# A state-space scan with its side work reordered, and a softmax attention with two heads packed on the array's rows

### What is the reference?

```python
# layer 2, for each batch; N = 16 states, 256 channels
dA = jnp.exp(dt_t[:, :, None] * A)
h = h * dA + (dt_t * u_t)[:, :, None] * B_t[:, None, :]
y = jnp.einsum('bdn,bn->bd', h, C_t)
...
y = (y + u * D_param) * silu(z)
return x + gate[:, None, :] * (y @ out_proj_w.T)
# layer 3, for each batch; 16 heads of 8
att = jnp.einsum('bnhl,bmhl->bnmh', q, k) + (1.0 - mask) * -1000000.0
att = jax.nn.softmax(att, axis=2)
y = jnp.einsum('bnmh,bmhl->bnhl', att, v)
```

### What does the change do?

In the scan VectorE makes the diagonals of the next batch behind step 2 of a batch instead of step 4; the gate moves from step 2 to 3 and the addition to x from 3 to 4. TensorE's output product and the opening of the new sum move from step 3 to 4, and the held back additions from step 4 (three of them) to 5 (four). The ring of products with C has six buffers instead of five.

In the attention a head's rows are packed to 54 (48 of q and k, 3 of mask, 3 of maxima), and two heads lie on one buffer, one at partition 0, one at partition 64. A product S2 of one head is issued next to a product S1 of the other half of the array's rows. There are three sets of buffers for q and k, loaded a whole batch at a time; the loads from the third batch on are issued by GpSimd, 14 for a batch, and the rows of maxima go alone on SyncE's queue in two transfers instead of three. The hardware loops over batches are unrolled. The first batch is loaded whole before its first product.

```diff
-                RING, HRING, DRING, BANKS = 4, 5, 3, 3
+                RING, HRING, DRING, BANKS = 4, 6, 3, 3
...
                         if b and k == 2:
                             odd_states(b - 1)
                         elif b and k == 3:
+                            pass
+                        elif b and k == 4:
                             output_projection(b - 1)
                             open_sum(b)
-                        elif b and k == 4:
-                            for late in range(t - 4, t - 1):
+                        elif b and k == 5:
+                            for late in range(t - 5, t - 1):
                                 add_up(late)
...
                         scan(t)
-                        if k == 2 and b:
-                            times_silu_z(b - 1)
-                        if k == 4 and b + 1 < B:
+                        if k == 2 and b + 1 < B:
                             diagonals(b + 1)
                         if k == 3 and b:
+                            times_silu_z(b - 1)
+                        if k == 4 and b:
                             into_x(b - 1)
...
-        MASK_AT, MAX_AT = 64, 96
-        KMAX, KEXP = MASK_AT + 3, MAX_AT + 3
+        MASK_AT = 6 * W3
+        MAX_AT = MASK_AT + 3
+        KMAX, KEXP = MAX_AT, MAX_AT + 3
+        GROUPS, GROUP = 2, 64
+        SLOTS = H3 // GROUPS
...
+        AHEAD = 3
...
-                qst = [sb(f"qst{p}", [128, H3, T], bf16, keep3) for p in range(2)]
-                kst = [sb(f"kst{p}", [128, H3, T], bf16, keep3) for p in range(2)]
+                qst = [sb(f"qst{p}", [128, SLOTS, T], bf16, keep3) for p in range(AHEAD)]
+                kst = [sb(f"kst{p}", [128, SLOTS, T], bf16, keep3) for p in range(AHEAD)]
...
+                def load_q(eng, b, done):
+                    p = b % AHEAD
+                    for g in range(GROUPS):
+                        at = g * GROUP
+                        for j, times in ((0, 3), (1, 2), (2, 1)):
+                            src = of_group(q_parts[b, j], g).unsqueeze(0)
+                            eng.dma_start(qst[p][at:at + times * W3, :, :],
+                                          src.to_broadcast([times, W3, SLOTS * T])).then_inc(done, 16)
+                            at += times * W3
...
-                        for j in range(3):
-                            sp.dma_start(qst[p][MAX_AT + j:MAX_AT + j + 1, i * HALF:(i + 1) * HALF, :],
-                                         nmT[i][j * HALF:(j + 1) * HALF, :]).then_inc(s_neg, 16)
...
+                        for g in range(GROUPS):
+                            at = g * GROUP + MAX_AT
+                            sp.dma_start(qst[b % AHEAD][at:at + 3, i * SLOTS // 2:(i + 1) * SLOTS // 2, :],
+                                         nmT[i][g * GROUP:g * GROUP + 3 * FOUR, :]).then_inc(s_neg, 16)
...
+                    def load_set(b):
+                        load_q(pool, b, s_ld[b % AHEAD])
+                        load_k(pool, b, s_ld[b % AHEAD])
+                        load_mask(pool, b, s_ld[b % AHEAD])
+
+                    load_set(2)
+                    for n in "qk":
+                        pool.wait_ge(s_written[1][n], 16 * 3)
+                    for b in range(1, B - 1):
+
+                        pool.wait_ge(s_pv, b * SETS)
+                        copy_v(b + 1, (b + 1) % 2)
+                        if b + 2 < B:
+                            pool.wait_ge(s_s2, b * PAIRS)
+                            load_set(b + 2)
...
+                            if not last_of_all and j == 0:
+                                if b:
+                                    pe.wait_ge(s_ld[(b + 1) % AHEAD], loaded((b + 1) % AHEAD, b + 2))
...
                             for i in range(2):
-                                h = 2 * j + i
+
+                                k, other = 2 * j + i, 2 * j + 1 - i
+                                if not last_of_all:
+                                    pe.wait_ge(s_mx, (b + 1) * H3 + (2 * j + i - 1))
                                 for mt in range(2):
-                                    last = pe.matmul(S2[j % 2][:, i, mt, :], kst[p][0:KEXP, h, mt * 128:(mt + 1) * 128],
-                                                     qst[p][0:KEXP, h, :], start=True, stop=True)
+                                    last = pe.matmul(S2[j % 2][:, i, mt, :], rows_of(kst[b % AHEAD], k, KEXP, slice(mt * 128, (mt + 1) * 128)),
+                                                     rows_of(qst[b % AHEAD], k, KEXP, slice(0, T)), start=True, stop=True)
+                                    if i == 1 and mt == 1:
+                                        last.then_inc(s_s2, 1)
+                                    if not last_of_all:
+                                        scores_for_max(b + 1, other, mt)
```

More of the change, by code:

```diff
@@ L1097, in cond_seq_kernel, with loaded, head_at @@
         QPARTS, KPARTS = (0, 0, 0, 1, 1, 2), (0, 1, 2, 0, 1, 0)
-        MASK_AT, MAX_AT = 64, 96
-        KMAX, KEXP = MASK_AT + 3, MAX_AT + 3
+        MASK_AT = 6 * W3
[3 more added lines that the diff above has]
+        SLOTS = H3 // GROUPS
+        TWO_ONES = 1.0 + 0x3F80 / 2 ** 23
         VW = 32
         HALF = H3 // 2
-        LOADS = 16 * 7
+        LOADS = 16 * 7 * GROUPS
+        AHEAD = 3
+        FIRST, MASK = 16 * 6 * GROUPS, 16 * GROUPS
+        def loaded(p, b):
+            return sum((MASK if at < 2 else LOADS) for at in range(p, b, AHEAD))
+        def head_at(k):
+            return k // GROUPS, k % GROUPS
         def softmax_layer():
@@ L1108, in softmax_layer @@
                 k_parts = nc.dram_tensor("k_parts", (B, 3, W3, H3, T), bf16, kind="Internal").ap()
-                s_ld = [[sem(f"t_ld{p}_{i}", keep3) for i in range(2)] for p in range(2)]
+                s_first = [sem(f"t_first{b}", keep3) for b in range(2)]
+                s_ld = [sem(f"t_ld{p}", keep3) for p in range(AHEAD)]
                 s_written = [{n: sem(f"s_written_{n}{h}", keep3) for n in "qk"} for h in range(HALVES)]
@@ L1127, in write @@
                                       s_written[h][n], 16)
[L1129 to L1149, removed]
@@ L1151, in softmax_layer, with of_group, load_mask @@
-                softmax_projections(vc, vs, qst, kst, identb, part, s_written, write, load)
-                softmax_attention(vc, vs, qst, kst, identb, yT, s_written, s_ld, write, load)
+                def of_group(rows_, g):
+                    return rows_.rearrange("c (g s) t -> g c (s t)", g=GROUPS)[g]
+                def load_mask(eng, b, done):
+                    p = b % AHEAD
+                    for g in range(GROUPS):
+                        eng.dma_start(kst[p][g * GROUP + MASK_AT:g * GROUP + KMAX, :, :],
+                                      mrow[:, b * T + 2 * N:b * T + 2 * N + T].unsqueeze(1).to_broadcast(
+                                          [3, SLOTS, T])).then_inc(done, 16)
@@ new lines, in load_k @@
+                def load_k(eng, b, done):
+                    p = b % AHEAD
+                    for g in range(GROUPS):
+                        at = g * GROUP
+                        for times in (3, 2, 1):
+                            src = k_parts[b, 0:times].rearrange("j c (g s) t -> g (j c) (s t)", g=GROUPS)[g] if times == 1 else \
+                                k_parts[b, 0:times].rearrange("j c (g s) t -> g j c (s t)", g=GROUPS)[g]
+                            eng.dma_start(kst[p][at:at + times * W3, :, :], src).then_inc(done, 16)
+                            at += times * W3
@@ L1153, in softmax_layer, with softmax_projections @@
+                softmax_projections(vc, vs, qst, kst, identb, nm, part, s_written, s_first, s_ld, write, load_mask, load_q, load_k)
+                softmax_attention(vc, vs, qst, kst, identb, nm, yT, s_written, s_first, s_ld, write, load_mask, load_q, load_k)
                 softmax_output(yT)
-        def softmax_projections(vc, vs, qst, kst, identb, part, s_written, write, load):
+        def softmax_projections(vc, vs, qst, kst, identb, nm, part, s_written, s_first, s_ld, write, load_mask, load_q, load_k):
@@ L1181, in _, with ones_around @@
                             write(sp, 0, n, j)
-                    sp.wait_ge(s["ones"], 2)
-                    load(sp, 0, 0, 0, s_written[0])
+                    sp.wait_ge(s["ones"], 2 * GROUPS)
+                    sp.wait_ge(s_written[0]["q"], 16 * 3)
+                    load_q(sp, 0, s_first[0])
+                    sp.wait_ge(s_written[0]["k"], 16 * 3)
+                    load_k(sp, 0, s_first[0])
                 @block.gpsimd
                 def _(pool):
+                    def ones_around(tile):
+                        for g in range(GROUPS):
+                            pool.memset(tile[g * GROUP + 32:(g + 1) * GROUP, :, :].bitcast(f32), TWO_ONES).then_inc(s["ones"], 1)
@@ L1187, in _ @@
                     pool.tensor_copy(identb[:, :], ident[:, :]).then_inc(s["identb"], 1)
-                    at = 0
```

(143 more changed lines are left out.)

16 lines of the change are left out of this document (9 added, 7 removed).

### What does the profiler show before the change?

How to read it: one execution, slowest core, us unless ns; L and a number is a source line. 1 busy time by engine, 2 the same in 40 slices (tenths; PEclk the granted TensorE clock), 3 DMA queues, 4 the chain that set the end, 5 groups by cost and what they waited for, 6 DMA issues and landing times. The chain is left out here.

```text
span 555.3 us, 10359 instructions
## 1 busy us (share of the span) xinstructions
PE 484.3 (87%) x4019; PEld 289.9 (52%) x4019; DVE 381.6 (69%) x482; ACT 319.3 (58%) x555; POOL 228.6 (41%) x170
## 2 busy tenths in 40 slices
PE   4999899996947799999999999696699998899784
PEld 2487358642326476766766677243145544455431
DVE  2473367249356979889898899337678888888223
ACT  4455762877465755666756757066036665566735
POOL 2330302150033999898898989496000000000000
PEclk9899899899967999999999999889559999999976
DMA  3400000000012232322322322005512221121002
GB/s 118 144 5 1 2 0 1 2 0 0 5 34 86 77 101 91 114 78 77 114 92 101 101 88 81 1 0 146 156 52 56 61 56 49 51 58 32 3 1 76
DMA packets 17005, 32.08 MB, mean 58 GB/s; under 512 B 3025, under 2 KB 10177, under 8 KB 16834
## 3 DMA queue, kind: packets, MB, share of 16 engines
q1 hardware_dynamic: 13210, 28.55, 16.7%
q10 hardware_dynamic: 3752, 2.93, 1.8%
HBM read 26.72 MB, written 4.33 MB: 56 GB/s over the span
## 5 line engine op out<-in xcount | busy, mean ns | idle before, releaser
L1091 POOL TENSOR_TENSOR hc<-hst,cs 128x1024 f32<-128x1024 f32 x64 | 160.7, 2541 | 24.4 <-DVE hst L1053 22.0
L1053 DVE TENSOR_TENSOR_SCAN hst<-dA,bu 128x1024 f32<-128x1024 f32 x64 | 141.9, 2266 | 5.7 <-PE bu L926 4.6
L1011 ACT ACTIVATE dA<-dt,acoef 128x256 f32<-128x256 f32 x256 | 107.7, 496 | 40.8 <-DVE hst L1053 40.8
L1480 ACT ACTIVATE E<-S 128x1024 f32<-128x1024 f32 x64 | 65.2, 1024 | 58.9 <-PE S L1429 58.7
L1499 DVE TENSOR_REDUCE mx<-S 128x2 f32<-128x512 f32 x128 | 84.1, 685 | 19.7 <-PE S L1361 17.0
L926 PE MATMUL bu<-diag,turned 64*128 64x128 f32 x1024 | 81.8, 296 | 9.8 <-DVE hst L1053 6.6
L926 PEld LDWEIGHTS bu<-diag,turned 64*128 64x128 f32 x1024 | 66.8, 193 | 38.4 <-issue 26.3
L954 PE MATMUL Py<-hc,ident 64*64 64x256 f32 x512 | 66.9, 390 | 4.2 <-POOL hc L1091 4.2
L954 PE MATMUL Pz<-hc,ident 64*64 64x256 f32 x512 | 66.9, 390 | 0.0
L1361 PE MATMUL S<-kst,qst 67*128 67x256 bf16 x256 | 54.9, 302 | 9.0 <-DMA kst<-k_parts 7.2
L1429 PE MATMUL S<-qst,kst 99*128 99x256 bf16 x256 | 50.5, 285 | 6.8 <-DMA qst<-nmT 6.4
(11 more groups left out here) (246 smaller groups left out, 733.8 us busy)
## 6 DMA issues: line engine op xcount, KB each, us to landing
cs<-c_rows SPq DMA_DIRECT2D x32, 512.0 KB, 3.7
w<-a_w SPq DMA_DIRECT2D x1, 1396.0 KB, 6.0
qst<-q_parts SPq DMA_DIRECT2D x14, 96.0 KB
kst<-k_parts SPq DMA_DIRECT2D x14, 96.0 KB
xT<-a_x SPq DMA_DIRECT2D x2, 512.0 KB, 5.5
out<-xT SPq DMA_DIRECT2D x4, 256.0 KB, 2.0
qst<-q_parts SPq DMA_DIRECT2D x14, 64.0 KB
kst<-k_parts SPq DMA_DIRECT2D x14, 64.0 KB
```

Of the source, the lines that this page charges most:

```text
L1011: act.activation(dA[t % DRING][:, n * T:(n + 1) * T], dt[c][:, toks_of(b)], ACT.Exp, scale=acoef[:, at:at + 1]).then_inc(s_dA, 1)
L1053: dve.tensor_tensor_scan(hst[t % RING][:, :], dA[t % DRING][:, :], banks_of(("step", t))[:, :], 0.0, ALU.mult, ALU.add).then_inc(s_h, 1)
L1091: pool.tensor_tensor(hc[t % HRING][:, :], hst[t % RING][:, :], cs[k % CRING][:, :], ALU.mult).then_inc(s_hc, 1)
L1480: act.activation(E[st % 2][:, 2 * (j % 2):2 * (j % 2) + 2, :, :], S2[j % 2][:, :, :, :], ACT.Exp).then_inc(s_e, 1)
```

### What were the times without the change?

| | |
|---|---|
| time, median of 3 | 558.36 us (558.17 to 562.65) |
| profiled execution | 556.98 us, span 555.3 us |
| TensorE matmul busy | 484.3 us, 87% |
| VectorE | 381.6 us, 69% |
| ScalarE | 319.3 us, 58% |
| GpSimd | 228.6 us, 41% |
| granted TensorE clock, mean | 0.919 of full |

### What happened to the run time?

New time over old: 0.971, so faster.

| | before | changed |
|---|---|---|
| time, median (10 runs each) | 561.1 us | 540.93 us (538.32 to 545.58) |
| ratio | | 0.971, 95% interval 0.9663 to 0.9757 |
| profiled execution, span | 555.3 us | 540.8 us |
| TensorE matmul busy | 484.3 us, 87% | 459.9 us, 85% |
| VectorE | 381.6 us, 69% | 381.3 us, 71% |

A forecast was written before the change was run, and what follows sets the result against it. VectorE paces the scan; in the attention TensorE led and VectorE becomes the limit. 558.4 less 8 (scan) and 12 (attention 11, start 1) is 538.4, plus 3 for late loads: 541 us, 530 to 564 in 8 of 10 cases.

The forecast's parts named there:

- perhaps 3: Attention: overlapping S1 and S2 on the array's two halves takes perhaps 3 us of TensorE's time off a batch.
- the 1.6 forecast: Attention: a batch falls from about 15.2 to 13.6 us, saving 1.6 us in each of seven batches, 11 us together.
- the way to the other side: Attention: 14 issues on GpSimd's queue, 1.2 us each, make loads late; slower by over 1% had chance 0.19.
- The 567 us: Whole kernel's time if GpSimd's slow issues cost five batches some 4.5 us each against the kernel before.
- the 1 us of the start: Attention's start: no more wait for the second half of the first batch's load, saving perhaps 1 us.
- The 3 us added for late loads: Whole kernel: 3 us added to the forecast sum for loads that now and then come late.
- The caution about TensorE: Scan: TensorE is busy 174.18 of 187 us, so of VectorE's 12.2 us wait only 8 us were counted as saved.

### Why was the prediction right: the attention gave more, the scan and the start less?

**The main cause is the overlap of S1 (scores for the maxima of the next batch) and S2 (scores to be exponentiated in this one) on the two halves of TensorE's rows, kept fed by loads that stand on a queue of their own.** The changed kernel took 540.93 us, 0.971 of the kernel before, some 16 us less. With each S1 put on the same rows as the S2 before it, and nothing else changed but the order of the maxima that goes with it, the kernel took 552.42 us, 11.5 us more, and a batch of the attention 14.84 us instead of 13.6. With the overlap kept but the loads issued by SyncE in one piece, it took 553.3 us and a batch 15.8 us, because the rows of maxima, small transfers that S2 needs, stood behind 14 loads; some of that loss may come from the granted clock, 0.94 in 420 to 500 us instead of 1.00. The two effects don't add up: without either one, most of the gain is lost.

The Trainium skill, TensorEngine Tiling (Array Packing), Tiling Modes, Key Properties, says that tiles operate independently, so that matmuls on different tiles run in parallel. The trace agrees: pairs of products start within 0.01 us of each other and a pair follows every 0.12 us, where on the same rows a single product follows every 0.11 us.

**The attention, step by step.** The prediction said that TensorE, at 37.46 of 40 us, led before, that the overlap would make VectorE the limit, and that a batch would fall to 13.6 us. All three came out: VectorE is busy 37.97 of 40 us and a batch takes 13.6. Of TensorE's time the overlap took 2.0 us a batch (67.72 us busy in five batches without it, 57.76 with it), where perhaps 3 had been forecast. The saving was 2.0 us a batch instead of the 1.6 forecast, because a row had been misread: its 15.20 us are GpSimd's idle time ahead of the copy of v, and from copy to copy it was 15.6 us. With 15.6 the prediction's own working, 34.81/40 of a batch, gives 13.6 us before any gaps; that the batch came out to the tenth is luck, since VectorE's own work also fell, from 13.4 to 12.8 us a batch. From the first S2 to the last output the attention lost 13.4 us, where 11 had been forecast.

**Of the 2.0 us, 1.25 are isolated, 0.75 are not.** No run tried the unrolled loops, SyncE's queue free of loads or the two transfers instead of three apart. Compare the traces of the kernel before and of the changed kernel with S1 on the same rows as S2, over five batches each. TensorE's waits for rows of maxima fell from 6.4 to 0.9 us, but waits of 5.5 us for VectorE's maxima took their place, so that its idle time is 6.80 us in the one and 6.49 in the other. Its busy time fell from 71.17 to 67.72 us, 0.69 us a batch. This points to TensorE's own order of work: the 16 products with v, which had run in two groups with products S1 between, now run in one go, 1.00 us instead of 1.25, four times a batch. It is argued from the traces and not shown by a run.

**GpSimd's queue, the way to the other side, did not bind.** The prediction feared 1.2 us for each issue. Each took 0.54 us, 7.5 us for a batch, and GpSimd then stood idle for 5.8 us. The 567 us that it gave for this don't follow from its terms: 558.4 - 8 + 5 x 4.5 is 572.9, or 568.7 with the 1 us of the start and two batches that save 1.6 us each. The 3 us added for late loads were not needed. The Trainium skill, DMA: Bandwidth & Descriptors, Issuing engines are not separate DMA queues, says that starting transfers from several engines saves only the issue time, usually small relative to the transfer. Here the issue time is what counts: with some 7.5 us of it in front of two small transfers that TensorE waits for, the kernel took 12.4 us longer. The measurement decides.

**The scan: 3 us instead of 8.** The prediction let the 12.2 us go for which VectorE waited for TensorE's last addition to Py, took a third off for TensorE's load, and so came to 8 us. The wait did go, 1.86 us in a batch of the later ones, but 1.2 of it came back. First, 0.55 us in the diagonals: they take 2.82 us instead of 2.27, since they now begin while GpSimd is in the midst of a multiplication. In two earlier batches they took 3.96 and 3.78 us; over the scan the eight take 24.0 us instead of 18.8. Before, the multiplication beside them was the one that was stretched (two took 6.74 us, others 2.4 each). The Trainium skill, SBUF — State Buffer, SBUF: two separate sides, says that VectorE with two SBUF inputs and GpSimd lock a shared port, and that whoever begins first keeps it for its whole instruction; the trace agrees, with 0.55 us as VectorE's share in a later batch. Second, 0.65 us ahead of step 7 of a batch's eight, where VectorE waits for TensorE behind four additions in one lump; the profile names ScalarE, whose work had long been done. With step 7's product ahead of the additions, the wait moved one step on and became 0.95 us. Putting the old scan back gave a batch of 22.58 us again, against 21.93, and a kernel of 545.67 us, 4.7 us more, too uncertain to tell 3 from 8 by itself. The caution about TensorE was right and too small.

**The start: 4.25 us lost instead of 1 gained.** The prediction saw only that the stall in the middle of the first batch's maxima would go, which it did. It did not count that the first product now waits for 12 loads instead of 7: SyncE issued them from 377.61 to 384.11 us, and the product began at 388.36, having waited 8.6 us instead of 4.9, though the projections had ended 3.8 us earlier than before. The stall that went was 2.3 us; in its place came a wait of 2.8 us, which the profile puts down to the second batch's rows, loaded whole by ScalarE's queue.

So the mechanism of the attention was right, and the sum came out by luck, because its errors cancelled. It forecast 17 us off 558.4; the profiled executions differ by 14.5 us, the ratio is worth 16. The scan gave 5 us less than forecast and the start 5.25 less; the attention gave 2.4 more, the allowance of 3 was not needed, and 2.4 us came from stretches that the change does not touch (0.84 ahead of the scan, 1.53 in the output).

### What carries over to other kernels?

Products of 54 and 51 rows shared the array here when neighbours in the instruction stream lay on different halves, and did not on the same half; the order alone was worth 11.5 us. When a faster engine shortens a stage, look at what else is issued on the queues that feed it: small transfers that somebody waits for should not stand behind a batch's loads. Work moved into a gap pays for the gap only in part if a neighbour on another engine slows it or if it leaves its own lump of work behind.

### What was not expected of the hardware?

The granted clock behind the scan is not the same from kernel to kernel, nor always from one execution of a kernel to the next, and it moves the time by about 4 us. In the scan's tail TensorE has little to do. In the changed kernel the clock then falls to 0.50, the lower level of 1.2 GHz, until about 362 us. The kernel before falls to 0.50 in the same way, from 358 to 366 us, so this is no part of the 14.5 us between the two. Busy time by stretch in the changed kernel:

```profile
346.00:350.00 4.00, 1.89 (x36) 0.92 (x32) 1.25 (x1) 0.00 (x0) 2.86 (x2) 1.00 0.00 0
350.00:354.00 4.00, 2.75 (x18) 0.61 (x10) 0.42 (x1) 0.60 (x1) 0.00 (x0) 0.74 0.00 0
354.00:358.00 4.00, 2.83 (x5) 1.68 (x6) 0.75 (x2) 0.00 (x0) 0.71 (x2) 0.50 0.00 0
```

In the kernel with step 7's product ahead of the additions it stays at the upper level, 2.4 GHz:

```profile
346.00:350.00 4.00, 2.79 (x56) 1.59 (x52) 1.06 (x1) 0.00 (x0) 3.80 (x2) 1.00 0.02 4
350.00:354.00 4.00, 2.42 (x20) 0.99 (x18) 0.69 (x1) 0.60 (x1) 0.00 (x0) 1.00 0.00 0
354.00:358.00 4.00, 3.15 (x10) 1.38 (x9) 0.48 (x1) 0.97 (x2) 2.22 (x4) 1.00 0.00 0
```

The last two products of the scan took 1.88 and 2.08 us in the former and 1.13 us each in the latter, and the projections, from the last addition to x to the last bias product, 21.84 against 19.51 us. That is 4.0 us in all, about the 4.5 us by which that kernel is shorter. The mean clock of its four runs is 0.932 to 0.941; that of the changed kernel's ten is 0.908 to 0.932, and the one at 0.932 took 538.32 us, as long as that kernel at the same clock (536.62 and 538.98 us). With the old scan put back, the profiled execution also kept the clock and took 539.8 us, while the others took 545.5 to 547.7. Why the rearranged product should keep the clock up is not shown.
